# A decoder block on one core: transposed halves on two semaphores, projection pieces one head earlier, 71 expert tiles

## The edit

In the attention the semaphore `xt_kept` becomes two, `xt_hi_kept` (ScalarE) and `xt_lo_kept` (VectorE), and ScalarE's wait ahead of its second half goes. The first half is transposed and rounded at head 15 of the sequence before (`x_transposes(*after_next, (0,))`, `keep_t_hi(*after_next, (0,))`), the second stays at head 0; VectorE subtracts the first half at head 0 and the second at head 1. The pieces of q, k and output and the adding of the output move: q and k by one head, output from 11, 11, 12, 12 to 10, 11, 11, 12; v stays. In the experts' part the last round has 11 tiles in place of 12. The function `rounds` and the ends of the engines' programs follow from that.

```diff
- xt_kept = sem("xt_kept")
+ xt_hi_kept = sem("xt_hi_kept")
+ xt_lo_kept = sem("xt_lo_kept")
...
- Q_SLOTS, K_SLOTS, O_SLOTS, V_SLOTS = (3, 4, 5, 6), (7, 8, 9, 10), (11, 11, 12, 12), (13, 14, 14, 15)
- X1_SLOTS = (13, 14)
+ Q_SLOTS, K_SLOTS, O_SLOTS, V_SLOTS = (2, 3, 4, 5), (6, 7, 8, 9), (10, 11, 11, 12), (13, 14, 14, 15)
+ X1_SLOTS = (12, 13)
...
  # TensorE, q_or_k
- pe.wait_ge(xt_kept, b * 4 + 4)
+ pe.wait_ge(xt_hi_kept, b * 2 + 2)
+ pe.wait_ge(xt_lo_kept, b * 2 + 2)
...
  # TensorE, spread_inverses
- pe.wait_ge(xt_kept, batch(k, par) * 4 + (2 * 4 + 2 * half + 2))
+ pe.wait_ge(xt_lo_kept, batch(k, par) * 2 + (2 * 2 + half + 1))
...
  # TensorE, step
  if has_after and h == 0:
-     x_transposes(*nxt)
+     x_transposes(*nxt, (1,) if has_before else (0, 1))
...
+ if has_after_next and h == H - 1:
+     x_transposes(*after_next(k, par), (0,))
  probs_transposes(k, par, h)
...
  # VectorE, step
- if has_after and h == 1:
-     keep_t_lo(*nxt)
+ if has_after and h < 2:
+     keep_t_lo(*nxt, (h,))
...
  # ScalarE, keep_t_hi
- if half:
-     act.wait_ge(xt_kept, batch(k, par) * 4 + 2)
  act.activation(xn_t[0][:, 2 * half:2 * half + 2, :], ps_proj[:, half, :], ACT.Copy)\
-     .then_inc(xt_kept, 1)
+     .then_inc(xt_hi_kept, 1)
...
  # ScalarE, step
- keep_t_hi(*nxt)
+ keep_t_hi(*nxt, (1,) if has_before else (0, 1))
...
+ if has_after_next and h == H - 1:
+     keep_t_hi(*after_next(k, par), (0,))
...
  # experts
+ LAST_ROUND = RING - 1
...
- for r in range(per_round):
+ for r in range(per_round if k == 0 else LAST_ROUND):
      emit(k, r, k == n - 1)
...
- return not (last and r + ahead >= RING)
+ return not (last and r + ahead >= LAST_ROUND)
...
- weigh(N_TILES // RING - 1, RING - 1)
+ weigh(N_TILES // RING - 1, LAST_ROUND - 1)
```

More of the change, by code:

```diff
@@ L439, in _, with x_transposes @@
             def _(pe):
-                def x_transposes(k, par):
+                def x_transposes(k, par, halves):
                     b = batch(k, par)
                     pe.wait_ge(xn_ready, b * TT + TT)
-                    for half in range(2):
+                    for half in halves:
                         if not is_first(k, par):
@@ L595, in _ @@
                 pe.wait_ge(consts, 2)
-                x_transposes(0, 0)
+                x_transposes(0, 0, (0, 1))
                 for w, done, halves in ((wq, q_done, 2), (wk, k_done, 4)):
@@ L626, in normalise, with keep_t_lo @@
                                       ALU.subtract, ALU.mult).then_inc(xn_ready, 1)
-                def keep_t_lo(k, par):
-                    for half in range(2):
-                        dve.wait_ge(xt_kept, batch(k, par) * 4 + (2 * half + 1))
+                def keep_t_lo(k, par, halves):
+                    for half in halves:
+                        dve.wait_ge(xt_hi_kept, batch(k, par) * 2 + (half + 1))
                         dve.tensor_tensor(xn_t[1][:, 2 * half:2 * half + 2, :],
                                           ps_proj[:, half, :].rearrange("p (c t) -> p c t", t=T),
-                                          xn_t[0][:, 2 * half:2 * half + 2, :], ALU.subtract).then_inc(xt_kept, 1)
+                                          xn_t[0][:, 2 * half:2 * half + 2, :], ALU.subtract).then_inc(xt_lo_kept, 1)
                 def keep_q_lo(k, par, half):
@@ L774, in _ @@
                 split_lo(1)
-                keep_t_lo(0, 0)
+                keep_t_lo(0, 0, (0, 1))
                 dve.wait_ge(consts, 3)
@@ L818, in _, with keep_t_hi @@
             def _(act):
-                def keep_t_hi(k, par):
-                    for half in range(2):
+                def keep_t_hi(k, par, halves):
+                    for half in halves:
                         act.wait_ge(xt_done, batch(k, par) * 2 + (half + 1))
-                        if half:
-                            act.wait_ge(xt_kept, batch(k, par) * 4 + 2)
                         act.activation(xn_t[0][:, 2 * half:2 * half + 2, :], ps_proj[:, half, :], ACT.Copy)\
-                            .then_inc(xt_kept, 1)
+                            .then_inc(xt_hi_kept, 1)
                 def keep_v(k, par, tt):
@@ L939, in _ @@
                 split_hi(1)
-                keep_t_hi(0, 0)
+                keep_t_hi(0, 0, (0, 1))
                 split_hi(2)
@@ L1581, in _ @@
                 for i in range(BUFS):
-                    sp.wait_ge(y_scattered[i], N_TILES // BUFS * 16)
+                    sp.wait_ge(y_scattered[i], (N_TILES // BUFS - (i >= BUFS - (RING - LAST_ROUND))) * 16)
             @block.gpsimd
```

## What the kernel has to compute

```
x = x + attention(layernorm(x))          # 16 heads of 32, softmax(q k^T * scale - slope * |i - j|) v, output projection
x = x + gated_conv(ctx, ctx, layernorm(x))
x = x + experts(layernorm(x))            # 8 experts, the best 2 for each token

order = argsort(ids)                     # pairs (token, expert) sorted by expert: 2 * 4096 = 8192 pairs
h   = up * silu(gate)                    # gate, up = row @ expert_gate_up[e], 256 each
out = scatter_add(token, (h @ expert_down[e]) * score)
```

## Where the time went without the edit

| | before |
|---|---|
| time, median of 3 runs | 1599.93 us (1598.84 to 1601.66) |
| the profiled execution, its own time | 1592.94 us |
| its span | 1591.2 us |
| TensorE busy over the span | 1450.3 us (91%) |
| attention, 60 to 690 us: TensorE waits for xn_t_lo before L511 | 18.3 us |
| the same stretch: TensorE waits for probs before L547 | 7.3 us |
| TensorE busy, 1400 to 1580 us (experts) | 178.47 of 180 us |

### Profiler output for the unedited kernel

One profiled execution on the slowest core, in us unless ns is written; L12 is line 12 of the kernel. 1 busy time (PEld: TensorE's weight loads), 2 busy tenths in 40 slices (PEclk: granted clock), 3 DMA queues, 4 the chain that ended last, 5 costly groups with the idle time before them and its releaser, 6 DMA issues. The chain is left out here.

```text
span 1591.2 us, 33738 instructions
## 1 busy us (share of the span) xinstructions
PE 1450.3 (91%) x8809; PEld 1213.5 (76%) x8810; DVE 1120.9 (70%) x3227; ACT 853.1 (54%) x2155; POOL 647.7 (41%) x834
## 2 busy tenths in 40 slices
PE   5899999999999999977999889996982999999997
PEld 5788888888878888855777767775971888888885
DVE  4787777777777777765888888889565555555554
ACT  3777777677777677763332132230332555555554
POOL 2011111111111111013988638883666355555553
PEclk9999999999999999988999999998555999999999
DMA  7443333433444434354311331113694465555662
GB/s 197 108 112 97 99 83 97 103 99 93 106 106 106 106 93 106 94 225 180 111 53 53 145 133 55 57 47 110 153 240 96 71 117 102 104 107 105 107 110 47
DMA packets 89732, 172.26 MB, mean 108 GB/s; under 512 B 26336, under 2 KB 26336, under 8 KB 88608
## 3 DMA queue, kind: packets, MB, share of 16 engines
q1 hardware_dynamic: 59840, 115.12, 26.9%
q0 software_dynamic: 18176, 35.80, 12.2%
q10 hardware_dynamic: 11616, 20.27, 4.1%
HBM read 78.10 MB, written 44.79 MB: 77 GB/s over the span
## 5 line engine op out<-in xcount | busy, mean ns | idle before, releaser
L1159 PE MATMUL ps_y<-pairs,taps 128*128 128x288 f32 x1280 | 313.4, 408 | 6.8 <-DVE prods L1293 3.5
L1159 PEld LDWEIGHTS ps_y<-pairs,taps 128*128 128x128 f32 x1280 | 243.6, 191 | 76.1 <-issue 8.7
L867 ACT ACTIVATE probs<-neg_scores,neg_max 128x256 f32<-128x256 f32 x512 | 255.3, 505 | 25.2 <-DVE neg_max L670 25.1
L670 DVE CUSTOM_DVE_ANT_0 neg_scores<-ps_scores,alibi 128x256 f32<-128x256 f32 x512 | 194.8, 418 | 89.8 <-PE ps_scores L536 61.8
L877 ACT ACTIVATE probs_t<-ps_probs_t 128x512 f32<-128x512 f32 x208 | 124.1, 597 | 128.7 <-PE ps_probs_t L547 128.7
L2063 DVE TENSOR_TENSOR down_lo<-w_down,down_hi 128x1024 fp32r<-128x1024 f32 x72 | 88.3, 1226 | 132.5 <-ACT down_hi L1847 132.5
L1649 POOL DMA_INDIRECT out<-y_row,back x72 | 113.4, 1575 | 150.4 <-DMA out<-y_row,back 103.8
L547 PE MATMUL ps_probs_t<-ident,probs 128*128 128x128 f32 x1024 | 157.5, 277 | 11.5 <-ACT probs L867 11.4
L1198 ACT ACTIVATE q_ring<-q_g 128x512 f32 (+1 forms) x64 | 40.2, 630 | 217.4 <-DVE ps_y L1286 206.6
L418 POOL COPY inv_wide<-inv_sum 128x512 f32<-128x512 f32 x32 | 20.6, 673 | 319.2 <-DVE inv_sum L686 319.2
L547 PEld LDWEIGHTS ps_probs_t<-ident,probs 128*128 128x128 f32 x1024 | 122.8, 142 | 25.6 <-ACT probs L867 11.4
(11 more groups left out here) (210 smaller groups left out, 3716.2 us busy)
## 6 DMA issues: line engine op xcount, KB each, us to landing
q_stack<-q_hi SPq DMA_DIRECT2D x128, 128.0 KB, 2.3
k_stack<-k_hi SPq DMA_DIRECT2D x128, 128.0 KB, 2.3
taps<-kernel_pad SPq DMA_DIRECT2D x64, 256.0 KB, 3.1
x_in<-in_x SPq DMA_DIRECT2D x16, 512.0 KB, 3.5
q_stack<-q_lo SPq DMA_DIRECT2D x64, 128.0 KB, 2.3
k_stack<-k_lo SPq DMA_DIRECT2D x64, 128.0 KB, 2.3
x_rows<-x_mid SPq DMA_DIRECT2D x16, 512.0 KB, 3.0
ctx_g<-in_ctx_t SPq DMA_DIRECT2D x2, 4096.0 KB, 12.3
```

Source lines behind the costliest of these rows:

```text
L670: last = dve.tensor_tensor_reduce(neg_scores[h % 2][:, tt, :], ps_scores[h % 2][:, tt, :], alibi[h % 2][:, P - P * tt:P - P * tt + T], -Q_ ...
L867: last = act.activation(probs[h % 2][:, tt, :], neg_scores[h % 2][:, tt, :], ACT.Exp, bias=neg_max[par][:, h, tt:tt + 1], scale=-1.0, accu ...
L1159: last = pe.matmul(ps_y[par][:, lc, :].rearrange("p (b q) -> p b q", b=GB)[:, :, 0:PAIRS], taps[r][:, block_cols:block_cols + P], pairs[r] ...
```

## Expected

TensorE was taken to bound both changed stretches, busy over 90% of the time in the attention. The terms 14 - 2 + 3 + 4.8 summed to 20 us off, giving 1580 us, range 1570 to 1590 us.

## On the chip

Change in run time: -1.6%.

The change makes the kernel faster: 1574.08 us (1572.96 to 1575.43, 4 runs) against 1599.38 us (1597.68 to 1601.66, 4 runs), ratio 0.9841 with a 95% interval of 0.9824 to 0.9858, that is 22.7 to 28.1 us off, 1.6% in the middle.

What follows compares the result with a forecast made beforehand.

Steps and rivals of the forecast that it cites:

- 14 - 2 + 3 = 15: Attention: 14 us from shorter waits before the spread, minus 2 us for new probs waits, plus 3 us of clock.
- this chain: Before the spread of the inverses: copy, subtraction, second copy over one semaphore; TensorE loses 18.3 us waiting for xn_t_lo.
- Size at the sequences outside the loop's turns: Attention, eight other batches: about 0.55 us off each, 4 us together, as VectorE's own order of work becomes the limit.
- Size at the loop's turns: Attention where the loop turns: the spread's second half starts 1.4 us earlier in about seven batches, 10 us together.
- Moving q, k, v and output pieces by one head should be worth nothing: Attention: moving these pieces by one head moves equal work, so no gain by itself.
- The half at head 15: Attention: first half transposed and copied one head earlier, part of the 1.4 us gain in each of about seven batches.
- New waits for probs: Attention, head 15: four transposes and a copy move in, causing new waits on probs, 2 us lost.
- the way to the other side: Attention: earlier projection pieces wait for inverses' copy on ScalarE, 1.5 us in each of 15 batches, 1604 us; slower 0.04.
- The clock: Attention: granted clock falls after idles, costing some 8 us in all; shorter idles should spare 3 us.
- The tile: Experts' loop: one tile of 72 goes, the drain behind the last stays, 4.8 us off.
- the table of waits: Attention, 60 to 690 us: names TensorE's losses, 18.3 us before the spread of the inverses and 7.3 us for probs.

## Afterwards

### Why the time fell, and where the prediction was right and wrong

The forecast was 1580 us with a range of 1570 to 1590; the measured 1574.08 us lies in it. The gain was 25.3 us (22.7 to 28.1) where 20 were forecast. In the profiled executions the attention went from 624.9 to 606.8 us, 18.1 us off where 14 - 2 + 3 = 15 were forecast: 9.5 us at the five turns of the loop, with what the clock gave back there, and 9.0 us in the other ten intervals. That the sum came this near is in part luck: the single steps missed by more, in both directions, as told below.

**The main cause.** It is the separate counting. ScalarE no longer waits for VectorE's first subtraction before it rounds the second half. With two semaphores and without that wait, and all else as before, the kernel took 1576.01 us against 1593.28, ratio 0.9884 (0.9861 to 0.9907), more than half of the whole gain (0.9841), and the attention 13.2 us less. The prediction named this chain, and it was right: TensorE's wait for the subtraction fell from 18.3 to 9.1 us with the counting alone, and to 6.6 us with the full change. The new slots alone gave 0.9961 and the tile alone 0.9952.

**Size at the sequences outside the loop's turns (forecast 0.55 us each, in eight): too small.** The forecast had VectorE's own order of work keep TensorE waiting for the rest. It does not: a sequence fell from 41.53 to 40.58 us with the counting alone and to 40.6 us with the full change. The 0.95 us are the 0.70 us ahead of the spread and, not foreseen, the 0.27 us for probs that stood at head 4. With nine such sequences and the last, shorter interval it came to 9.0 us where 4 were forecast.

**Size at the loop's turns (forecast 1.4 us each, in seven): right for one, but there are fewer.** From the widening to the second half of the spread it was 4.52 us before and 3.20 after at the turn near 293 us. There are five turns, not seven. From one widening to the next they gained 2.7, 3.6, 1.3, 1.3 and 0.6 us, in order of time: the two large ones where the clock had fallen before and not after, the small one where it fell in both. Without the clock that is about 6.5 us (five times 1.3), where 10 were forecast.

**"Moving q, k, v and output pieces by one head should be worth nothing": wrong.** With the slots alone the kernel took 1587.29 us against 1593.28 (4.3 to 8.1 us off), and 0.4 us went from each sequence, with the old counting (41.53 to 41.12) and with the new (40.58 to 40.20). Equal work is not equal time when it fills a head that had none: head 2 carried no piece, TensorE ran through it and then was held up: for probs at head 4 in the kernel before (0.27 us), for neg_max in the kernel with only the counting changed (0.22 us, its weight load). With the old counting this is the whole of it: the step of head 4, with the same pieces in both, takes 3.76 us before and 3.28 us with the slots, 0.48 us less where the sequence lost 0.41. With the new counting the steps of heads 3 and 4 take 2.33 and 3.34 us with the old slots and 2.11 and 3.28 us with the new, 0.28 of the 0.38 us; where the other 0.10 us lie is not shown.

**The half at head 15, which the forecast made part of the gain at the turns: no gain seen, and a loss inside an iteration.** With the separate counting, the new slots and 72 tiles, but both halves at head 0, the kernel took 1570.20 us against 1595.69 (ratio 0.9842, 0.9816 to 0.9868); with the half moved as well it took 1577.05 on the same chip (0.9878, 0.9854 to 0.9902). The intervals overlap slightly, but a sequence inside an iteration takes 40.20 and 40.60 us, and the attention 601.0 and 603.6 us. With the old slots the sequences lose 0.33 us too, while the attention came out the same (611.7 and 611.0 us), with three falls of the clock at the turns against one. Once ScalarE doesn't wait, doing four transposes earlier brings TensorE sooner to the inverses that GpSimd widens: the spread starts 0.58 us after the scores begin in place of 0.35, 0.13 us after the widening's end, and 0.15 us more pass in the spread, where its second half waits longer for the second subtraction. At the turns the idle time shrank from 1.58 us to about 0.2 + 1.2, and the interval stayed where it was (41.76 and 41.75 us). So the gain that the forecast saw in the moved half came from the counting and the slots.

**New waits for probs (forecast 2 us lost): none.** All waits for probs fell from 7.3 to 5.5 us. Nor did the way to the other side come about, that the earlier pieces of q wait for the copy of the inverses: the kernel after has no such wait between 60 and 690 us.

**The clock (forecast 3 us): of the right size, in part by luck.** In the kernel before the three turns with a fall of the granted clock took 44.47, 45.41 and 43.79 us from one widening to the next, the two without 43.07 and 43.35; after, the one with a fall took 43.19 and the others 41.76 to 42.02. That is some 4 us before and 1.3 us after, so about 3 us came back. But the forecast had the fall near 296 us alone cost 3.4 us; the clock stood at 0.5 (1.2 GHz) for 6.8 us there, and the interval was 2.2 us longer than those without a fall. In the one profiled execution of each kernel the clock fell behind some turns only: three of five before, one of five after, five of five with the slots alone, none of five with counting and slots, though TensorE stood idle for 1.58 to 1.97 us at each of these. What decides which turn gets a fall is not shown.

**The tile (forecast 4.8 us): right.** The rate of the loop is 4.8 us for each tile in both kernels. With 71 tiles alone 4.6 to 10.7 us went, and the stage from the first gate product to the last down product took 347.1 us, and 348.9 us in the full change, against 350.0 to 353.1 us with 72. From the start of the last product to the end it is 8.8 us both before and after.

The parts add up: the whole change of the attention with 72 tiles has a ratio of 0.9878 (15.6 to 23.3 us off) and the tile alone 0.9952; their product is 0.9831, against 0.9841 measured for both.

The forecast took the table of waits as naming all that TensorE loses. A sequence can differ without a wait in the list. Between the kernel with the counting alone and the one with counting and slots 0.38 us went from a sequence, and TensorE is shown busy throughout in both (window, its length, busy time of PE, PEld and the others):

```profile
327.68:368.26 40.58, 40.58 (x323) 34.66 (x320) 33.21 (x116) 29.88 (x93) 6.78 (x18) 1.00 0.41 104
```

```profile
321.38:361.58 40.20, 40.20 (x322) 34.53 (x320) 33.31 (x116) 30.12 (x93) 6.87 (x18) 1.00 0.42 105
```

The Trainium skill, in Perfetto Trace Analysis, section Identifying the Most-Contended Engine, says that matmul busy time is a poor measure of how near a kernel is to its limit, because pipelined matmuls look smaller in a trace, and names weight-load busy time among the better ones. The traces agree as far as they go: the matmuls show 100% in both, the weight loads 85% in the longer sequence and 86% in the shorter. What told the two apart here is the time from the start of one group to the start of the next.

**What stays open.** Why ScalarE starts about 2 us late at each turn of the loop wasn't tried. The Trainium skill, in Runtime: NRT & Kernel Launch, section Instruction fetch mechanics, says that a taken branch whose target lies outside the pages at hand has to be fetched by a transfer first; no run here shows whether that is the cause. The full change without the half at head 15 and with 71 tiles wasn't run either; from 1570.20 us and a tile of 4.8 us it is estimated at about 1565 us on the chip where the kernel before takes 1595.69 us.

### What to carry to other kernels

When two engines count on one semaphore, look for waits that exist only to keep its count unambiguous: here one such wait of ScalarE chained copy, subtraction, copy, subtraction, and giving each engine its own semaphore and dropping that wait took 1.2% off the kernel. Before work is moved earlier to hide a wait, find what the engine meets next when the wait is gone; here the moved transposes brought TensorE sooner to the next producer, and a sequence inside an iteration became 0.4 us longer. And pieces of filler work are worth placing in the step that has none, even where the engine seems busy and the waits listed are short.

### What the runs showed of the hardware that was not expected

The granted clock of TensorE doesn't follow from the length of the idle time before it alone: in the kernel before it fell to half (1.2 GHz) behind idle times of 1.63 + 0.70 us at 296 us and 1.82 + 0.27 at 553 us, and not behind 1.58 + 0.70 at 383 or 1.86 + 0.70 at 468 us. For the kernel with counting and slots, two windows that hold such turns, with idle times of 1.97 and 1.58 us, and a clock of 1.00 in both:

```profile
199.00:213.00 14.00, 12.26 (x109) 11.33 (x110) 11.85 (x38) 12.90 (x40) 2.00 (x2) 1.00 0.10 38
363.00:377.00 14.00, 12.42 (x111) 11.38 (x111) 11.90 (x38) 12.90 (x40) 2.34 (x2) 1.00 0.12 38
```
